# Weighing the experts' products straight out of PSUM, an output norm on ScalarE, and one 256 KB store for each sequence

## The diff under test

In the last layer VectorE adds the bias and multiplies with the coefficients in one instruction that reads the PSUM bank, over four banks; the shared expert gets its bias alone. The clipping comes afterwards: ScalarE clips within its rounding to the high part, and for odd steps clips `weighed` in place first, so that GpSimd can subtract; for even steps VectorE clips within its subtraction. The output norm is applied by ScalarE (`NormOnAct`). GpSimd adds a sequence to x at step 13 in place of 11. Each sequence's 256 KB are stored from SyncE's queue once they are added, and the 2 MB store at the end goes. In the second layer the router norm's moments are taken at step 0 in place of 3, and its power after the first weighing in place of the third.

```diff
@@ -1019,6 +1019,8 @@
                         next_front.norm.take_power(pool, 0)
                         next_front.second_power(pool, 0, first=True)
                     weigh(b, 1)
+                    if b + 2 < SEQS:
+                        r.norm.take_power(pool, b + 2)
                     weigh(b, 2)
                     if last:
                         next_front.norm.take_power(pool, 1)
@@ -1027,8 +1029,6 @@
                     weigh(b, 3)
                     if b >= 1:
                         norm_out.take_power(pool, b - 1)
-                    if b + 2 < SEQS:
-                        r.norm.take_power(pool, b + 2)
                     weigh(b, 4)
                     if b >= 1:
                         add(b - 1)
@@ -1196,7 +1196,7 @@
                             r.choose(dve, b + 1)
                         if not first and i == 3:
                             out_moments(b - 1, 1 - p)
-                        if b + 2 < SEQS and i == 3:
+                        if b + 2 < SEQS and i == 0:
                             r.take_moments(dve, b + 2)
 
                 r.take_moments(dve, 0)
@@ -1249,7 +1249,8 @@
           .then_inc(self.slot_loaded[n % self.SLOTS], 16)
 
 
-def relu_experts_layer(nc, banks, x, ident, minus_half, x_loaded, front, w, high, low, bits_done, weights_loaded, weights_count):
+def relu_experts_layer(nc, banks, x, ident, minus_half, x_loaded, front, w, high, low, bits_done, weights_loaded, weights_count,
+                       store_x, x_stored):
 
 
 
@@ -1270,14 +1271,13 @@
         def sem(name):
             return ctx.enter_context(nc.semaphore("re_" + name))
 
-        hidden_bank, sum_bank, out_bank = banks[1:3], banks[5:7], banks[7]
+        hidden_bank, sum_bank, out_bank = banks[1:5], banks[5:7], banks[7]
         r = front.r
         GROUP, SLOTS = front.GROUP, front.SLOTS
         GROUPS = E // GROUP
         coef_slots = front.coef_slots + [sb(f"coefs{i}", [P, GROUP, TOK]) for i in range(1, SLOTS)]
         front.coef_slots = coef_slots
-        norm_out = Norm(sb, sem, "norm_out", minus_half, x_loaded)
-        hidden = sb("hidden", [P, HIDDEN, TOK])
+
         weighed = sb("weighed", [P, HIDDEN, TOK])
         weighed_high = sb("weighed_high", [P, PARTS, TOK], FP32R)
         weighed_low = sb("weighed_low", [P, PARTS, TOK], FP32R)
@@ -1289,7 +1289,7 @@
         yn = sb("yn", [P, TILES, C])
 
         first_product = sem("first_product")
-        hidden_done = sem("hidden_done")
+        clipped = sem("clipped")
         weighed_done = sem("weighed_done")
         high_done = sem("high_done")
         low_even_done = sem("low_even_done")
@@ -1298,6 +1298,7 @@
         sum_copied = sem("sum_copied")
         out_moved = sem("out_moved")
         yn_done = sem("yn_done")
+        norm_out = NormOnAct(sb, sem, "norm_out", minus_half, x_loaded, yn_done)
         x_added = sem("x_added")
 
         def take_low(engine, b, i, first, done):
@@ -1307,9 +1308,14 @@
             if not first or i >= PARTS:
 
                 engine.wait_ge(summed, n + 1 - PARTS)
-            source = hidden if i == 0 else weighed
-            engine.tensor_tensor(weighed_low[:, s, :], source[:, i % HIDDEN, :], weighed_high[:, s, :].bitcast(FP32),
-                                 ALU.subtract).then_inc(done, 1)
+            if i % 2 == 0:
+                low = engine.scalar_tensor_tensor(out=weighed_low[:, s, :], in0=weighed[:, i % HIDDEN, :], scalar=0.0,
+                                                  in1=weighed_high[:, s, :].bitcast(FP32), op0=ALU.max,
+                                                  op1=ALU.subtract)
+            else:
+                low = engine.tensor_tensor(weighed_low[:, s, :], weighed[:, i % HIDDEN, :],
+                                           weighed_high[:, s, :].bitcast(FP32), ALU.subtract)
+            low.then_inc(done, 1)
 
         with nc.Block() as block:
 
@@ -1318,13 +1324,22 @@
                 def spread(n):
                     if n >= SLOTS:
                         before = n - SLOTS
-                        sp.wait_ge(weighed_done, before // GROUPS * E + (before % GROUPS + 1) * GROUP)
+                        sp.wait_ge(weighed_done, before // GROUPS * STEPS + 1 + (before % GROUPS + 1) * GROUP)
                     front.spread(sp, n)
+
+                def store(b):
+                    sp.wait_ge(x_added, b + 1)
+                    store_x(sp, b)
 
                 for n in range(1, SEQS * GROUPS):
                     if n % GROUPS == 0:
                         r.keep(sp, n // GROUPS)
+                    if n % GROUPS == 1 and n >= 2 * GROUPS:
+                        store(n // GROUPS - 2)
                     spread(n)
+                store(SEQS - 2)
+                store(SEQS - 1)
+                sp.wait_ge(x_stored, 16 * SEQS)
 
             @block.gpsimd
             def _(pool):
@@ -1342,7 +1357,7 @@
                             r.norm.take_power(pool, b + 2)
                         if not first and i == 7:
                             norm_out.take_power(pool, b - 1)
-                        if not first and i == 11:
+                        if not first and i == 13:
                             add(b - 1)
 
                 low_bits(pool, w2, high_2, low_2, high_bits_done, low_bits_done, before=1)
@@ -1353,29 +1368,21 @@
 
             @block.scalar
             def _(act):
-                def relu(b, i, first):
-                    n = b * STEPS + i
-                    act.wait_ge(first_product, n + 1)
-
-                    if i == HIDDEN:
-                        act.wait_ge(low_even_done, b * (STEPS // 2) + 1)
-                    elif i > HIDDEN:
-                        act.wait_ge(weighed_done, b * E + i - HIDDEN)
-                    elif not first:
-                        act.wait_ge(weighed_done, b * E + i + 1 - HIDDEN)
-                    act.activation(hidden[:, i % HIDDEN, :], hidden_bank[i % 2][:, :], ACT.Relu,
-                                   bias=w["b1"][:, i:i + 1]).then_inc(hidden_done, 1)
-
                 def take_high(b, i, first=False):
                     n = b * STEPS + i
-                    if i > 0:
-                        act.wait_ge(weighed_done, b * E + i)
-                    else:
-                        act.wait_ge(hidden_done, n + 1)
+                    act.wait_ge(weighed_done, n + 1)
+                    if i % 2 == 1:
+                        act.activation(weighed[:, i % HIDDEN, :], weighed[:, i % HIDDEN, :], ACT.Relu)\
+                           .then_inc(clipped, 1)
+                        act.wait_ge(clipped, n // 2 + 1)
                     if not first or i >= PARTS:
                         act.wait_ge(summed, n + 1 - PARTS)
-                    source = hidden if i == 0 else weighed
-                    act.activation(weighed_high[:, i % PARTS, :], source[:, i % HIDDEN, :], ACT.Copy).then_inc(high_done, 1)
+                    act.activation(weighed_high[:, i % PARTS, :], weighed[:, i % HIDDEN, :], ACT.Relu).then_inc(high_done, 1)
+
+                def out_apply(b):
+                    if b >= 1:
+                        act.wait_ge(x_added, b)
+                    norm_out.apply(act, b, lambda t: yn[:, t, :], lambda t: out_bank[:, t * P:(t + 1) * P])
 
                 def copy_sum(b, p):
                     act.wait_ge(summed, STEPS * b + STEPS)
@@ -1383,13 +1390,14 @@
 
                 def body(b, p, first=False, last=False):
                     for i in range(STEPS):
-                        relu(b, i, first)
                         if i >= 1:
                             take_high(b, i - 1, first)
                         elif not first:
                             take_high(b - 1, STEPS - 1)
                         if not first and i == LAG:
                             copy_sum(b - 1, 1 - p)
+                        if not first and i == 11:
+                            out_apply(b - 1)
                         if not last:
                             if i == 1:
                                 r.move_xT(act, b + 1, 1 - p)
@@ -1406,15 +1414,16 @@
                     body(b, b % 2, first=b == 0, last=b == SEQS - 1)
                 take_high(SEQS - 1, STEPS - 1)
                 copy_sum(SEQS - 1, 1)
+                out_apply(SEQS - 1)
 
             @block.tensor
             def _(pe):
                 def first_product_of(b, p, i, first):
-                    if not first or i >= 2:
-                        pe.wait_ge(hidden_done, b * STEPS + i - 1)
+                    if not first or i >= HIDDEN:
+                        pe.wait_ge(weighed_done, b * STEPS + i + 1 - HIDDEN)
                     if i == 0:
                         pe.wait_ge(r.x_low_done, b + 1)
-                    r.product(pe, b, p, hidden_bank[i % 2][:, :], high["w1"][:, i, :], low["w1"][:, i, :])\
+                    r.product(pe, b, p, hidden_bank[i % HIDDEN][:, :], high["w1"][:, i, :], low["w1"][:, i, :])\
                      .then_inc(first_product, 1)
 
```

(41 more changed lines are left out.)

## The computation

```python
xt = x.reshape(n, d)
shared = jax.nn.relu(xt @ sW1 + sb1) @ sW2 + sb2
logits = xt @ router_W + router_b
probs = jax.nn.softmax(logits / T, axis=-1)
top_p, top_i = jax.lax.top_k(probs, K)            # K = 3 of E = 15
cw = jnp.zeros((n, E), dtype=probs.dtype)
cw = cw.at[jnp.arange(n)[:, None], top_i].set(top_p)
h = jax.nn.relu(jnp.einsum('nd,edh->neh', xt, eW1) + eb1)
ye = jnp.einsum('neh,ehd->ned', h, eW2) + eb2
routed = jnp.einsum('ned,ne->nd', ye, cw)
return (shared + routed).reshape(b, l, d)
```

## Baseline

| what | value |
|---|---|
| time, median of 3 runs | 924.31 us (923.37 to 926.42) |
| the profiled execution's own time; its span | 924.5 us; 922.8 us |
| busy in the span: PE, DVE, ACT, POOL | 715.8, 696.6, 499.4, 470.3 us |
| 620 to 910 us (the last layer and the end of the one ahead of it): PE, DVE, ACT, POOL | 241.4, 238.2, 197.2, 153.4 us of 290 |
| L1366, ScalarE's clipping in the last layer | 128 x 679 ns, 86.9 us |
| L1378, ScalarE's high part | 120 x 629 ns, 75.5 us |
| L1311, low part on POOL and on DVE | 64 x 1383 ns and 56 x 850 ns |
| L63, the output norm applied on DVE, L100 a like norm on ACT | 28 x 397 ns (9.5 us), 28 x 482 ns |
| L1248, broadcast of five coefficients | 24 x 1280 KB, 9.1 us to landing |

### Profiler output for the unedited kernel

How to read it: one execution, slowest core, us unless ns; L and a number is a source line. 1 busy time by engine, 2 the same in 40 slices (tenths; PEclk the granted TensorE clock), 3 DMA queues, 4 the chain that set the end, 5 groups by cost and what they waited for, 6 DMA issues and landing times. The chain is left out here.

```text
span 922.8 us, 16422 instructions
## 1 busy us (share of the span) xinstructions
PE 715.8 (78%) x5728; PEld 522.5 (57%) x5728; DVE 696.6 (75%) x1818; ACT 499.4 (54%) x971; POOL 470.3 (51%) x479
## 2 busy tenths in 40 slices
PE   3487898988854877888468888896589888988892
PEld 1265666766643765666235555555467666666671
DVE  5565887787744877678479889887388889888992
ACT  4343555554434433434436666663667776777671
POOL 7433565555453655446344444454445455545552
PEclk9688999999986999899779888896799999999996
DMA  5414332223050112111000000000422443144313
GB/s 144 91 33 92 73 68 53 52 49 71 5 132 24 71 48 70 69 47 47 0 1 1 1 1 0 1 1 0 156 83 112 167 173 121 58 168 173 130 44 91
DMA packets 40530, 62.75 MB, mean 68 GB/s; under 512 B 7864, under 2 KB 32072, under 8 KB 37376
## 3 DMA queue, kind: packets, MB, share of 16 engines
q1 hardware_dynamic: 40448, 61.71, 22.8%
HBM read 46.24 MB, written 2.47 MB: 53 GB/s over the span
## 5 line engine op out<-in xcount | busy, mean ns | idle before, releaser
L1490 DVE TENSOR_TENSOR re_weighed<-re_hidden,re_coefs 128x512 f32<-128x512 f32 x120 | 118.7, 994 | 30.5 <-ACT re_hidden L1366 29.8
L1311 POOL TENSOR_TENSOR re_weighed_low<-re_weighed,re_weighed_high 128x512 fp32r<-128x512 f32 x64 | 88.5, 1383 | 103.7 <-ACT re_weighed_high L1378 103.7
L264 POOL TENSOR_SCALAR_AFFINE_SELECT at_probs<-at_probs 128x512 f32<-128x512 f32 x128 | 81.3, 638 | 103.6 <-ACT at_probs L359 102.5
L579 DVE TENSOR_REDUCE at_neg_max<-bank 128x4 f32<-128x512 f32 x128 | 86.1, 686 | 55.1 <-PE bank L450 54.1
L359 ACT ACTIVATE at_probs<-bank 128x512 f32<-128x512 f32 x128 | 75.8, 595 | 92.7 <-PE bank L476 92.5
L1378 ACT ACTIVATE re_weighed_high<-re_weighed 128x512 fp32r<-128x512 f32 x120 | 75.5, 629 | 52.4 <-DVE re_weighed L1490 52.3
L1366 ACT ACTIVATE re_hidden<-bank,b 128x512 f32<-128x512 f32 x128 | 86.9, 679 | 12.9 <-PE bank L863 12.7
L861 PE MATMUL bank<-rer_x_high,high_w 128*128 128x512 f32 x128 | 57.8, 452 | 14.2 <-PEq L1725 8.8
L1435 PE MATMUL bank<-re_weighed_high,re_high_w 128*128 128x512 f32 x128 | 53.0, 414 | 19.6 <-DVE re_weighed_low L1311 18.8
L1013 POOL TENSOR_TENSOR sw_weighed<-sw_hidden,sw_coefs 128x512 f32<-128x512 f32 x32 | 41.0, 1282 | 51.8 <-DVE sw_hidden L1171 51.6
L445 PE MATMUL bank<-at_mask,ident_bf 128*128 128x512 bf16 x128 | 51.7, 404 | 11.3 <-DVE at_neg_max L579 7.7
(11 more groups left out here) (297 smaller groups left out, 2003.6 us busy)
## 6 DMA issues: line engine op xcount, KB each, us to landing
re_coefs<-rer_coefs_kept SPq DMA_DIRECT2D x24, 1280.0 KB, 9.1
sw_coefs<-swr_coefs_kept SPq DMA_DIRECT2D x64, 128.0 KB, 2.9
at_q_rows<-at_q SPq DMA_DIRECT2D x48, 128.0 KB
at_k_rows<-at_k SPq DMA_DIRECT2D x48, 128.0 KB
out<-x_tokens SPq DMA_DIRECT2D x1, 2048.0 KB, 8.7
w<-in_L_ffn_eW SPq DMA_DIRECT2D x2, 960.0 KB
at_q_rows<-at_max_partsT SPq DMA_DIRECT2D x48, 8.0 KB, 2.4
x_tokens<-in_L_attn_x SPq DMA_DIRECT2D x1, 256.0 KB, 2.7
```

The source lines that it names most:

```text
L264: pool.affine_select(out=slot, in_=slot, compare_op=ALU.is_ge, fill=0.0, base=0, pattern=[[0, GROUP], [1, P]], channel_multiplier=-1)\
L579: dve.tensor_reduce(neg_max[:, t, g * GROUP:(g + 1) * GROUP], score_bank[u % 2][:, :].rearrange("p (j k) -> p j k", k=P), AX.X, ALU.max, n ...
L1311: engine.tensor_tensor(weighed_low[:, s, :], source[:, i % HIDDEN, :], weighed_high[:, s, :].bitcast(FP32), ALU.subtract).then_inc(done, 1)
L1490: dve.tensor_tensor(weighed[:, i % HIDDEN, :], hidden[:, i % HIDDEN, :], coef_slots[slot][:, (i - 1) % GROUP, :], ALU.mult).then_inc(weigh ...
```

## On the chip

The edit saved 5.1% of the run time.

The kernel after takes 877.40 us (median of 4 runs, 876.96 to 878.56) against 924.77 us before (923.37 to 926.42, 4 runs). The ratio is 0.9489, with a 95% interval of 0.947 to 0.9508: 47.4 us less. The profiled execution has a span of 875.9 us, 46.9 less than before.

The account below looks back on a forecast made before the run. The prediction saw no saturated engine in the last layer and took TensorE's 35 us of stalls as the most it could give back. 22 + 5 + 5 = 32 us off 924.3 gave 892 us, range 875 to 909.

Parts of the forecast that it names:

- three sources: Gains forecast in the last layer (22 us), the second layer (5 us) and at the kernel's end (5 us).
- The last layer: forecast 22 us: In the last layer, 22 of TensorE's 35 us of stalls come back; the rest stays for the router's small steps.
- the two stalls: TensorE's last-layer weight loads wait 25.5 us for VectorE's low parts and 9.5 us for clipping to free a PSUM bank.
- The norm leaving VectorE: In the last layer, the output norm moves to ScalarE, taking 9.5 us of work off VectorE.
- Four banks: In the last layer, VectorE reads PSUM directly over four banks, with clipping out of the product's way; bank stall 9.5 us.
- The weighing's length: In the last layer, VectorE's multiplication falls from 994 to 684 ns with a PSUM operand, VectorE's total to about 87.6 us.
- The second layer: forecast 5 us: Earlier moments and power cut waits of 18.4 us (ScalarE) and 10.3 us (TensorE); half taken, as GpSimd's power delays the second weighing.
- The end: forecast 6 us less 1 for the norm: At the end, a 256 KB store lands in 2.7 us, 2 MB in 8.7; the norm's shift and apply cost about 1.
- The way to the other side: Stores in SyncE's queue delay coefficient broadcasts by 6 us in six sequences: 36 us lost, 928 us; chance slower 0.04.

## Looking back

### Why the prediction came out on the right side, and its sizes too small

Predicted were 892 us (875 to 909), measured were 877.4, which is 2.4 us inside the range's lower end. The direction and its three sources held. All three terms were too small: 22, 5 and 5 us were forecast for the last layer, the second layer and the end, and 29.5, 8.1 and 6.2 came (the last is 6.7 for the store less 0.5 for the norm).

**The main cause.** The last layer ran at VectorE's pace, and VectorE's multiplication of two SBUF operands was held up when it began while GpSimd was busy with an SBUF instruction: 994 ns on average over 120, up to 2385, with a median of 692. Of 83 that the timeline lists singly, 30 were held up, and all of these ended 0.54 to 0.56 us after a GpSimd instruction. With one operand in PSUM none was (744 ns on average, at most 754). With ScalarE clipping ahead of the product into SBUF again, and four banks, norm, stores and second layer as after, the kernel took 899.2 us; with the same pass writing back to PSUM it took 879.6 us. The operand's place is thus 19.7 us by medians, and 15.9 us in the last layer's stretch of the two profiled executions (from its first coefficient store to its last addition, 247.7 and 231.8 us). It is the largest single part of the 47.4 us. The prediction had this gain in its sum of VectorE's work, but took the 994 ns for the instruction's length and had no word of what held it up.

**The last layer: forecast 22 us, measured 29.5 us** from its first coefficient store to its last addition. The prediction counted TensorE's stalls for the low parts and for a free bank (35 us), let 13 of them stay because of the router's small steps on VectorE, and took no others. The mis-sized term is this count. Of the two stalls 10.1 us were left, so 24.9 us went and not 22; the other 4.6 us are from stalls that the sum did not have. In four whole sequences before, from the fourth's coefficient store to the eighth's, 2.5 us of weight loads waited for the normalized x and 2.5 us for its transposed high part, and both waits are gone after. The 35 us were not exceeded, but they were no upper bound. A better one was the length of a sequence against TensorE's busy time: 30.7 us fell to 26.7, with TensorE at 96%.

**The norm leaving VectorE: more than its own time.** The prediction counted it as 9.5 us of VectorE's work without a price (seven of the eight sequences; all eight are 10.9 us). Added alone to the kernel before (with the addition to x two steps later) it gave 11.8 us (913.8 us). In the same four sequences 122.6 us became 115.2, 7.4 less, while VectorE's busy time fell by 5.0 us. Its waits for ScalarE's clipped values fell too, from 10.2 to 8.1 us, and the two are 7.1 of the 7.4; why these waits fell was not settled. Put back alone in the kernel after it costs 1.1 us in four sequences: the same work is worth much where its engine sets the pace and little where TensorE does.

**Four banks: named as one cure for the stalls, worth nothing alone.** The prediction took the 9.5 us of waiting for a bank as time to be given back. Four banks added to the kernel before left it at 925.4 us (ratio 0.9998); two banks in the kernel after cost 0.8 us in four sequences. The wait was real, but behind it stood others: when it was taken away, weight loads in four sequences waited 14.8 us and not 13.0 for VectorE's low parts, and 6.1 us and not 2.5 for the router's normalized x.

**The weighing's length: forecast 684 ns, measured 744 ns.** The 684 ns were from an instruction of the second layer with a PSUM operand and a constant. The new one adds a bias from a column in SBUF as well. A plain multiplication out of PSUM took 687 ns. All 128, with the eight of the shared expert at 751 ns, took 93.8 us and not the forecast 87.6. VectorE's total still fell, by 14.2 us in four sequences. The even low parts still read two SBUF operands, and they went from 850 to 928 ns.

**The second layer: forecast 5 us, measured 8.1 us,** from its first coefficient store to its last addition, and rather more in other executions. The same stretch took 152.3 us in the profiled execution of the kernel before, 154.2 to 156.3 in the three others with the old order, and 142.7 to 144.3 in all six with the new one. The direction was right; the half taken off was wrong. GpSimd's power, now between the first and the second weighing, was to delay the second. The second weighing waits for VectorE's hidden values anyway, and starts 0.2 us after the norm's shift is done. With the old order put back alone, the kernel took 888.9 us, 11.5 more, and the wait of 18.4 us for the shift returned.

**The end: forecast 6 us less 1 for the norm.** It gave 6.2 us. The store's part is 6.7 us (from the last addition's start to the end 10.7 us, then 4.0). From the copy of the last sum to the last addition's start it took 5.6 us before and 6.1 after, 0.5 us more. With one 2 MB store put back the kernel took 886.1 us.

**The way to the other side did not come.** The prediction gave as a rival that each store, waiting in SyncE's queue ahead of two of the three coefficient broadcasts, would make them late to the sixth weighing. The 24 broadcasts landed in 6.6 us (median), not 9.1, and no wait of VectorE for them shows in the trace. With the stores taken out of the queue four sequences took 106.5 us, against 106.6 with them.

**How the parts add up.** The last layer's stretch took 258.6 us in the kernel before, 247.7 with the norm moved, 247.7 again with four banks, the stores and the second layer's new order besides, 231.8 with the operand in PSUM, and 229.1 in the kernel after. In this order the norm is 10.9 us, the operand's place 15.9 and the rest 2.7. The order matters: with everything changed but the norm, four sequences had already lost 14.9 of their 16.0 us. The parts by medians (19.7, 11.8, 11.5 and 8.7 us, and 2.2 between the clipping into PSUM and the kernel after) sum to 53.9, over 47.4: each was taken against another partner and they carry the scatter of the clock. Between the second layer's last addition and the last layer's first coefficient store the kernel after was 2.3 us shorter, which no edit explains: the kernel with nothing but the norm moved has the old code there and took 204.5 us, as long as the kernel after.

### What to carry to other kernels

When VectorE and GpSimd both work on SBUF, look at the spread of an instruction's durations: a median far under the mean (692 and 994 ns here) was time spent held up, and leaving one operand in PSUM removed it though the arithmetic stayed the same. A wait on the critical engine is worth what stands behind it: compare the length of a round with each engine's busy time in it, and test a cure alone before counting its wait as gain. Moving a small task off the engine that sets the pace can be worth more than the task's own time, and next to nothing once another engine sets it.

### What the runs showed of the hardware that was not expected

VectorE's hold-up is no matter of the operation: `tensor_tensor` with a PSUM operand (ScalarE clipping back into PSUM) had a maximum of 693 ns, and `scalar_tensor_tensor` on two SBUF operands, the low part of the kernel after, one of 1778:

```profile
L1312 DVE SCALAR_TENSOR_TENSOR re_weighed_low<-re_weighed,re_weighed_high x64: 674/686/1778, 658.1 to 861.3; 128x512 fp32r<-128x512 f32 x64
```

The granted clock of TensorE in the unchanged end of the RWKV layer differs between executions. In the kernel after, 620 to 640 us:

```profile
620.00:630.00 10.00, 5.06 (x17) 3.35 (x17) 5.99 (x28) 2.93 (x8) 2.25 (x3) 0.50 0.00 0
630.00:640.00 10.00, 9.93 (x53) 7.64 (x54) 8.95 (x51) 5.73 (x12) 4.88 (x6) 0.88 0.01 2
```

In the run with two banks, at the same place of the program:

```profile
620.00:630.00 10.00, 4.95 (x16) 3.24 (x16) 6.05 (x27) 2.93 (x8) 2.25 (x3) 0.50 0.00 0
630.00:640.00 10.00, 9.92 (x32) 7.30 (x33) 8.76 (x47) 3.93 (x9) 4.87 (x6) 0.54 0.00 0
```

TensorE was little used from 620 to 630 us in both (5 of 10 us busy) and busy throughout the next ten. In the kernel after it was back at full clock (2.4 GHz) between 632 and 634 us; with two banks it stayed at half clock (1.2 GHz) until 638 to 640 us and did 32 matmuls where the other execution did 53. The last layer's first coefficient store came at 645.6 us and not at 642.9 us. The kernel after with the norm on VectorE (645.6) and the one with a single store (646.2) show the same lateness, so differences of 2 to 3 us between medians of these runs are not read as effects of their edits. In the ten profiled executions the stretch from the second layer's last addition to this store took 204.2 to 204.6 us six times and 206.9 to 207.7 us four times. The kernel before is one of the four (206.9 us; it was at half clock from 636 to 646 us with TensorE busy), and that is the 2.3 us that the kernel after was shorter there.
